# Fused embedding gather, CIN and top layers: rings of the low parts, kinds of places in a layer, and the schedule of the gathers

## The chip, the cores and the metric

One Trainium2 chip, one core. The metric is the device time of one launch in microseconds (us). TensorE, VectorE, ScalarE and GpSimd are PE, DVE, ACT and POOL in the profile, SyncE is SP.

## The reference

For 1024 rows, 39 embedding tables of 16 columns are gathered by index, then a three-layer compressed interaction network works on each of the 16 columns d by itself:

```python
e = stack([tbl_f[ids[:, f]] for f in range(39)], axis=1)      # (1024, 39, 16)
h = e
for i, (W, b) in enumerate(...):                               # W: (39 * fields of h, 128)
    z = einsum('bfd,bgd->bfgd', e, h)
    cur = relu(einsum('bfgd,fgl->bld', z, W.reshape(39, -1, 128)) + b)
    h, direct = cur[:, :64], cur[:, 64:]                       # the last layer: direct = cur
z = concatenate(directs, axis=1).sum(-1)                       # (1024, 256)
y = relu(relu(concat(z, dense_ctx) @ W_top1 + b1) @ W_top2 + b2) @ W_top3
```

## The kernel before, in words

**Work and tiles.** The batch is cut into 8 tiles of 128 rows, each tile into 4 chunks of 4 columns d (q = 0 to 3), so there are 32 chunks with 512 moving columns (128 rows by 4 d). Each chunk goes through CIN layer 0, whose products need only x, and then twice through the same loop over ten places, once for CIN layer 1 (`layer` 0 in the code, phase "L1") and once for CIN layer 2 (`layer` 1, phase "L2"). I call these two the first and the second half of a chunk. Layer 0 of the next chunk stands between them.

**A place.** VectorE multiplies a pair of x tiles (128 x 1024) with h; TensorE contracts the product with a weight pair. `KINDS` (L45) gives each place its kind:

- T: the tile and a half that remain (L685, L687), the half split by ScalarE and VectorE.
- W, whole: the product goes to `z` and TensorE takes it in fp32 (L805), no other engine takes part.
- P, split by way of GpSimd: product in `zfull` (L690), ScalarE rounds it to `zhigh` (fp32r, L543), GpSimd subtracts and gives `zlow` (L440).
- V, split by way of VectorE: product in PSUM `zp` (L694), ScalarE rounds it, VectorE itself subtracts (`low_part`, L702). There is one `zp`, so a V product can only come after the low part of the V before it.

For P and V TensorE makes four matmuls on `zhigh` (main, L811) and, three places later (`LOW_LAG`), two on `zlow` (low pass, L821). Low parts that are left over come after the last place.

**Rings.** `zhigh` and `zlow` both have 4 slots that P and V share in order of place. ScalarE may write a slot of `zhigh` when the main matmuls and the low part of the split four before are done. A low part may write `zlow` when the low pass of the split four before is done (`low_free`, L256).

**Order on the engines**, all written out by hand. VectorE (L711): products in order of place; a V's low part comes once two more products are out (`VECTOR_LAG`), or just before the next V product, or at the end of the half. After the first half it makes the products of layer 0 for the next chunk. ScalarE (L610): the high parts in order of place; in the first half `evacuate2` of the chunk before at o = 4, at its end `evacuate1`, which makes h for the second half; in the second half, behind the high part of o = 6, `evacuate0` (two writes of h, one of dir) and at q = 0 the relu of the top layer, at o = 7 `dup_copy` (xdup). At q = 2 of a tile the first half also holds three `copy_rows` at o = 2, 4, 6, and the first of them waits until all 39 gathers of the next tile have landed:

```python
if k == 0:
    act.wait_ge(gathered, gathers(bt + 1))
```

GpSimd (L472): per half its four low parts with the sums over chunks between them, and behind them a slice of gathers (`gather_part`, L465), one indirect DMA for each field. The slices stand in `GATHER`: a tile's gathers run from the second half of q = 2 two tiles before to the second half of q = 1 of the tile before. The first gather waits for the indices and for the copies of the tile before. SP loads the x tiles, the shifted tiles for layer 0 (1792 KB a chunk) and, at the end of q = 1, behind a wait for the gathers, the indices of the tile after next.

Of the kernel before, what the change touches and what calls it, by code (L numbers as in the profile page):

```python
# [7 lines left out]
FP32R = mybir.dt.float32r  # L8
# [4 lines left out]
B, F, D = 1024, 39, 16  # L13
# [3 lines left out]
N = 512  # L17
DQ = N // BT
CPB = D // DQ
# [22 lines left out]


ORDER = (9, 8, 0, 1, 2, 3, 4, 5, 6, 7)
KINDS = ("TPVPPVPWVW", "TPVPPVPWVW")  # L45
QUAD_ORDER = (4, 0, 1, 2, 3)
WHOLE_RING = 2
POOL_RING = 4
SPLIT_RING = 4


def places(kinds):

    return tuple((layer, o) for layer in range(2) for o in range(XPAIRS) if KINDS[layer][o] in kinds)


SPLIT = places("PV")
# [12 lines left out]
COL_W3 = COL_BT2 + M_TOP2 // 128  # L70
COLS = COL_W3 + M_TOP2 // 128
ADDS = CPB - 1
GATHER = (0, 5, 11, 16, 22, 27, 34, F)
GATHERED_AHEAD = 3
EARLY = 30
VECTOR_LAG = 2
LOW_LAG = 3
# [21 lines left out]
def build(nc, dense_t, ids, tables, w0_fwd, w0_rev, w1, w2,  # L99
          wt1, wt2, columns, ident, x_dram, out):  # L100
    with ExitStack() as ctx:
        def sb(name, shape, dt=FP32):
            return ctx.enter_context(nc.sbuf_tensor(name, shape, dt))

        def psum(name, shape, dt=FP32):
            return ctx.enter_context(nc.psum_tensor(name, shape, dt))
# [13 lines left out]
        whigh = sb("whigh", [128, len(SPLIT), 2, L], FP32R)  # L120
# [19 lines left out]
        ztile = sb("ztile", [128, N])  # L140
        zfull = sb("zfull", [128, POOL_RING, 2, N])
        zhigh = sb("zhigh", [128, SPLIT_RING, 2, N], FP32R)
        zlow = sb("zlow", [128, SPLIT_RING, 2, N], FP32R)
        zlast = sb("zlast", [128, N], FP32R)

        cyclic = z[:, 0:1, :, :].rearrange("p s t n -> p (s t n)")[:, 0:DQ * CYCLES * F].rearrange(
# [15 lines left out]
        zp = psum("zp", [128, 2, N])  # L162
# [52 lines left out]
        def mains(s, phase, g, last=False):  # L215

            off = {"L1": 0, "L0": XPAIRS, "L2": XPAIRS if last else XPAIRS + G0}[phase]
            return G0 + GROUPS * s + off + g + 1
# [5 lines left out]
        class Group:  # L224
# [3 lines left out]
            def __init__(self, s, q, layer, o, last=False):  # L228
                self.layer, self.o, self.kind = layer, o, KINDS[layer][o]
                ref = s if isinstance(s, int) else CPB + q  # L230
                lap = 0 if isinstance(s, int) else s - ref

                def counted(kinds):
                    of = places(kinds)
                    first = len(of) * ref + sum(place < (layer, o) for place in of)
                    return first, first + 1 + len(of) * lap

                def main_of(kinds, nth):
                    of = places(kinds)
                    if nth < 0:  # L240
                        return 0
                    layer_, o_ = of[nth % len(of)]
                    return mains(nth // len(of), ("L1", "L2")[layer_], o_) + GROUPS * lap

                self.main = mains(s, ("L1", "L2")[layer], o, last)
                self.tile_free = 0 if isinstance(s, int) and s + layer == 0 else (
                    mains(s, "L1", 0) if layer else mains(s - 1, "L2", 0))
                if self.kind == "W":
                    nth, self.whole = counted("W")
                    self.slot = nth % WHOLE_RING  # L250
                    self.slot_free = main_of("W", nth - WHOLE_RING)
                elif self.kind in "PV":
                    nth, self.split = counted("PV")
                    self.slot = nth % SPLIT_RING
                    self.high_free = main_of("PV", nth - SPLIT_RING)
                    self.low_free = self.split - SPLIT_RING  # L256
                    pool, self.pool_done = counted("P")
                    vector, self.vector_done = counted("V")
                    self.pool_slot = pool % POOL_RING

                    self.pool_before = self.vector_before = 0
                    if nth >= SPLIT_RING:
                        before = places("PV")[(nth - SPLIT_RING) % len(SPLIT)]
                        lap_ = (nth - SPLIT_RING) // len(SPLIT)
                        kind_ = KINDS[before[0]][before[1]]
                        of = places(kind_)
                        n = len(of) * lap_ + of.index(before) + 1 + len(of) * lap
                        if kind_ == "P":
                            self.pool_before = n
                        else:  # L270
                            self.vector_before = n

        for of_, ring_ in (("W", WHOLE_RING), ("PV", SPLIT_RING), ("P", POOL_RING)):
            assert CPB * len(places(of_)) % ring_ == 0

        def wait_past(eng, sem, n):

            if not isinstance(n, int) or n > 0:
                eng.wait_ge(sem, n)
# [17 lines left out]
        def more(bt):  # L297

            return not isinstance(bt, int) or bt < NBT - 1

        def tile_after_next(bt):

            return not isinstance(bt, int) or bt < NBT - 2
# [5 lines left out]
        def copies(bt):  # L309

            return COPIES * (bt + 1) - (COPIES - SPT)
# [13 lines left out]
        def first_tile(bt):  # L325
            return isinstance(bt, int) and bt == 0
# [81 lines left out]
        def _(pool):  # L408
            def gather(bt, f0, f1):
                if f0 == 0:  # L410
                    pool.wait_ge(idx_in, 16 * (bt + 1))
                    wait_past(pool, copied, copies(bt) - COPIES)
                    if not isinstance(bt, int):

                        pool.sem_inc(gather_turns)
                for f in range(f0, f1):
                    pool.indirect_dma_start(  # L417
                        out=emb[:, f * D:(f + 1) * D], out_offset=None, in_=tables[f],
                        in_offset=bass.IndirectOffsetOnAxis(ap=idx[:, f:f + 1], axis=0),
                    ).then_inc(early_gathered if first_tile(bt) and f < EARLY else gathered, 16)  # L420
# [16 lines left out]
            def low_part(grp):  # L437
                pool.wait_ge(high_ready, grp.split)
                wait_past(pool, low_done, grp.low_free)
                pool.tensor_tensor(zlow[:, grp.slot, :, :], zfull[:, grp.pool_slot, :, :],  # L440
                                   zhigh[:, grp.slot, :, :].bitcast(FP32), ALU.subtract).then_inc(pool_low, 1)

            def sum_second(bt, q, s):
# [19 lines left out]
                    fold(bt, 0, sum01, sum01_done)  # L463

            def gather_part(bt, q, layer):  # L465
                part = (2 * (q - 2) + layer - 1) if q >= 2 else GATHERED_AHEAD + 2 * q + layer
                if part >= 0:
                    tile = bt + 2 if q >= 2 else bt + 1
                    if tile_after_next(bt) if q >= 2 else more(bt):
                        gather(tile, GATHER[part], GATHER[part + 1])  # L470

            def step(bt, q, last):  # L472
                s = bt * CPB + q
                for layer in range(2):
                    done = 0
                    for o in range(XPAIRS):
                        if KINDS[layer][o] != "P":
                            continue
# [7 lines left out]

            gather(0, 0, F)
            pool.wait_ge(cyclic_made, CYCLES)
            gather(1, 0, GATHER[GATHERED_AHEAD])
            steps(pool, step)  # L490

        @block.scalar
# [155 lines left out]
        def _(dve):  # L648
# [50 lines left out]
            def low_part(grp):  # L699
                dve.wait_ge(high_ready, grp.split)  # L700
                wait_past(dve, low_done, grp.low_free)
                dve.tensor_tensor(zlow[:, grp.slot, :, :], zp[:, :, :],  # L702
                                  zhigh[:, grp.slot, :, :].bitcast(FP32), ALU.subtract).then_inc(vector_low, 1)

            def low_half(s, layer):
# [66 lines left out]
        def _(pe):  # L772
# [41 lines left out]
            def low_pass(bank, grp):  # L814
                k = SPLIT.index((grp.layer, grp.o))
                if grp.kind == "P":
                    pe.wait_ge(pool_low, grp.pool_done)
                else:
                    pe.wait_ge(vector_low, grp.vector_done)
                for i in range(2):  # L820
                    ins = pe.matmul(bank, whigh[:, k, i, :], zlow[:, grp.slot, i, :], start=False,  # L821
                                    stop=(grp.o == LAST_SPLIT[grp.layer] and i == 1))
                ins.then_inc(low_done, 1)

# [96 lines left out]
            for m in range(M_TOP1 // 128):  # L921
                pe.matmul(top_bank(0, m, True), wt1_sb[:, 1, m * 128:(m + 1) * 128], feat[:, 1, :],
                          start=False, stop=True).then_inc(top_sum[0], 1)
            for m in range(M_TOP2 // 128):
                for k in range(M_TOP1 // 128):
                    pe.wait_ge(top_ready[0], NBT + k)
                    ins = pe.matmul(top_bank(1, m, True), wt2_sb[:, k, m * 128:(m + 1) * 128], t1[:, k, :],
                                    start=(k == 0), stop=(k == M_TOP1 // 128 - 1))
                ins.then_inc(top_sum[1], 1)
            for k in range(M_TOP2 // 128):  # L930
                pe.wait_ge(top_ready[1], NBT + k)
                ins = pe.matmul(top[0:1, 0, :], cols_sb[:, COL_W3 + k:COL_W3 + k + 1], t2[:, k, :],
                                start=(k == 0), stop=(k == M_TOP2 // 128 - 1))
# [47 lines left out]
```

## Time and profile before

| | |
|---|---|
| time of 3 runs | median 1362.77 us (1362.3 to 1364.1) |
| the profiled execution's own time | 1366.7 us |
| its span, first to last instruction | 1364.9 us |
| PE, DVE, POOL, ACT busy | 1228.6, 1161.6, 981.9, 712.2 us (90, 85, 72, 52%) |
| mean granted TensorE clock | 0.975 |
| gathers | 312 indirect DMAs, mean 951 ns of GpSimd each |
| DMA | 245.97 MB, mean 180 GB/s |

Span and time differ by what lies around the first and last instruction. All rows come from this one execution. Engines overlap, so a busy share alone names no bound: the waits and the chain of work do.

### The profile page before, as it was taken

To read this page: it belongs to the slowest core of one execution; us is meant where nothing else is said; L and a number is where in the kernel's file an instruction comes from. 1 tells how busy PE (TensorE), PEld (TensorE's weight loads), DVE (VectorE), ACT (ScalarE), POOL (GpSimd) and SP (SyncE) were. 2 spreads that over 40 slices of the span, in tenths; PEclk is the share of its full clock that TensorE was granted. 3 is DMA by queue.
4 is the path that set the end of the run, shared out by engine and by line. 5 is a ranking of instruction groups with operands and counts; after the bars stand their busy time and mean duration, and the time that the engine had idled before them with its cause. 6 is when DMAs were issued, how large, how long until landed. Compare 5 with 4: busy or idle time off the path is not lost.

```text
span 1364.9 us, 15882 instructions
## 1 busy us (share of the span) xinstructions
PE 1228.6 (90%) x4412; PEld 799.4 (59%) x4412; DVE 1161.6 (85%) x1097; ACT 712.2 (52%) x877; POOL 981.9 (72%) x649
## 2 busy tenths in 40 slices
PE   0389799998998989998999989999899998999997
PEld 0245566665665656665666666666566665666665
DVE  2189799997998779999799979999799997999995
ACT  0245655554555455555555565555455646555553
POOL 7678768884886848986689776888488875564663
PEclk9989899998999989999999989999899998999998
DMA  6265666553666435666455556655366663555640
GB/s 162 55 220 197 214 220 205 177 188 106 216 222 222 150 106 191 218 221 223 136 189 181 179 201 220 201 177 180 109 220 221 223 220 108 185 192 178 220 154 1
DMA packets 116267, 245.97 MB, mean 180 GB/s; under 512 B 11314, under 2 KB 23587, under 8 KB 112260
## 3 DMA queue, kind: packets, MB, share of 16 engines
q1 hardware_dynamic: 99364, 238.40, 50.1%
q0 software_dynamic: 9984, 2.58, 2.6%
q10 hardware_dynamic: 6880, 4.53, 1.3%
q8 instruction: 18, 0.29, 0.1%
q14 instruction: 21, 0.17, 0.0%
HBM read 232.68 MB, written 12.78 MB: 180 GB/s over the span
## 4 chain that ended last, share of the span: by engine, by line
PE 45%; DVE 22%; issue 14%; ACT 8%; DMA 5%; POOL 5%; DVEq 1%; ACTq 1%; POOLq 0%; SPq 0%
PE acc L811 15%; PE acc L805 10%; PE acc L821 9%; DVE zfull L690 9%; PE acc L793 7%; ACT zhigh L543 4%; DVE zlow L702 4%; POOL emb L417 4%; DMA emb<-in_tbl,idx 4%; DVE zp L694 4%; ACT h L552 2%; DVE zlast L708 2%; DVE zp L687 2%; POOL zlow L440 1%; DVE ztile L685 1%
## 5 line engine op out<-in xcount | busy, mean ns | idle before, releaser
L440 POOL TENSOR_TENSOR zlow<-zfull,zhigh 128x1024 fp32r<-128x1024 f32 x256 | 609.9, 2397 | 265.1 <-ACT zhigh L543 234.4
L811 PE MATMUL acc<-zhigh,whigh 128*128 128x512 f32 x896 | 399.9, 446 | 65.5 <-ACT zhigh L543 64.4
L417 POOL DMA_INDIRECT emb<-in_tbl,idx x312 | 296.7, 951 | 101.3 <-issue 80.5
L811 PE MATMUL acc<-zhigh,wlow 128*128 128x512 f32 x896 | 362.8, 405 | 0.0
L821 PE MATMUL acc<-zlow,whigh 128*128 128x512 f32 x896 | 321.4, 452 | 5.0 <-POOL zlow L440 5.0
L543 ACT ACTIVATE zhigh<-zp 128x1024 fp32r<-128x1024 f32 x192 | 196.6, 1024 | 213.9 <-DVE zp L694 165.9
L690 DVE TENSOR_TENSOR zfull<-xb,h 128x1024 f32<-128x1024 f32 x256 | 305.9, 1215 | 2.0
L543 ACT ACTIVATE zhigh<-zfull 128x1024 fp32r<-128x1024 f32 x256 | 270.8, 1058 | 62.1 <-DVE zfull L690 48.3
L702 DVE TENSOR_TENSOR zlow<-zp,zhigh 128x1024 fp32r<-128x1024 f32 x192 | 234.2, 1220 | 78.3 <-PE acc L821 54.0
L811 PEld LDWEIGHTS acc<-zhigh,whigh 128*128 128x128 f32 x896 | 175.2, 196 | 159.7 <-ACT zhigh L543 117.5
L694 DVE TENSOR_TENSOR zp<-xb,h 128x1024 f32<-128x1024 f32 x192 | 235.9, 1229 | 12.0
L805 PE MATMUL acc<-z,w_sb 128*128 128x512 f32 x512 | 240.3, 592 | 0.0
L821 PEld LDWEIGHTS acc<-zlow,whigh 128*128 128x128 f32 x896 | 170.7, 191 | 95.4 <-issue 52.1
L811 PEld LDWEIGHTS acc<-zhigh,wlow 128*128 128x128 f32 x896 | 175.7, 196 | 42.4 <-issue 10.8
L793 PE MATMUL acc<-z,w_sb 117*128 117x512 f32 (+1 forms) x448 | 197.9, 592 | 2.9 <-DVE z L676 2.9
L552 ACT ACTIVATE h<-acc,cols_sb 64x512 f32<-64x512 f32 x128 | 83.2, 650 | 170.4 <-PE acc L821 157.7
L697 DVE TENSOR_TENSOR z<-xb,h 128x1024 f32<-128x1024 f32 x128 | 155.3, 1213 | 0.0
L793 PEld LDWEIGHTS acc<-z,w_sb 117*128 117x128 f32 (+1 forms) x448 | 84.6, 189 | 98.3 <-issue 91.6
L805 PEld LDWEIGHTS acc<-z,w_sb 128*128 128x128 f32 x512 | 96.5, 188 | 71.9 <-issue 61.5
L676 DVE TENSOR_TENSOR z<-z,dup 117x1536 f32<-117x1536 f32 (+1 forms) x93 | 124.1, 1387 | 5.0 <-DMA z<-x_dram 5.0
L549 ACT ACTIVATE zlast<-zp 128x512 fp32r<-128x512 f32 x64 | 38.2, 597 | 106.4 <-DVE zp L687 106.4
L685 DVE TENSOR_TENSOR ztile<-xb,h 128x512 f32<-128x512 f32 x64 | 43.7, 682 | 44.9 <-ACT h L552 38.1
(84 smaller groups left out, 641.5 us busy)
## 6 DMA issues: line engine op xcount, KB each, us to landing
xb<-x_dram SPq DMA_DIRECT2D x128, 1024.0 KB, 6.5
z<-x_dram SPq DMA_DIRECT2D x31, 1792.0 KB, 9.5
xb<-x_dram SPq DMA_DIRECT2D x32, 768.0 KB, 4.4
x_dram<-xdup SPq DMA_DIRECT2D x32, 390.0 KB
xb<-x_dram SPq DMA_DIRECT2D x64, 128.0 KB, 4.5
emb<-in_tbl,idx POOLq DMA_INDIRECT x312, 4.6
xb<-in_w ACTq DMA_DIRECT2D x14, 128.0 KB
wt_sb<-in_wt ACTq DMA_DIRECT2D x2, 512.0 KB
```

The costliest lines, as they stand in the source:

```text
L417: pool.indirect_dma_start(out=emb[:, f * D:(f + 1) * D], out_offset=None, in_=tables[f], in_offset=bass.IndirectOffsetOnAxis(ap=idx[:, f:f ...
L440: pool.tensor_tensor(zlow[:, grp.slot, :, :], zfull[:, grp.pool_slot, :, :], zhigh[:, grp.slot, :, :].bitcast(FP32), ALU.subtract).then_in ...
L543: act.activation(zhigh[:, grp.slot, :, :], src, ACT.Copy).then_inc(high_ready, 1)
L676: dve.tensor_tensor(tiles, tiles, dup[0:rows, :].unsqueeze(1).broadcast_to([rows, len(t), N]), ALU.mult).then_inc(z0_ready, 1)
L690: dve.tensor_tensor(zfull[:, grp.pool_slot, :, :], x, wide, ALU.mult).then_inc(full_ready, 1)
L694: dve.tensor_tensor(zp[:, :, :], x, wide, ALU.mult).then_inc(full_ready, 1)
L697: dve.tensor_tensor(z[:, grp.slot, :, :], x, wide, ALU.mult).then_inc(whole_ready, 1)
L702: dve.tensor_tensor(zlow[:, grp.slot, :, :], zp[:, :, :], zhigh[:, grp.slot, :, :].bitcast(FP32), ALU.subtract).then_inc(vector_low, 1)
L793: ins = pe.matmul(acc[:, bank, :], w0_sb[0:rows, t, :], z0[0:rows, t, :], start=(g == 0), stop=(g == G0 - 1 and i == len(layer0_tiles(g)) ...
L805: ins = pe.matmul(bank, w12_sb[:, k, i, :], z[:, grp.slot, i, :], start=False, stop=False)
L811: ins = pe.matmul(bank, part[:, k, i, :], zhigh[:, grp.slot, i, :], start=False, stop=False)
L821: ins = pe.matmul(bank, whigh[:, k, i, :], zlow[:, grp.slot, i, :], start=False, stop=(grp.o == LAST_SPLIT[grp.layer] and i == 1))
```

## The change

The third place of both layers becomes a whole pair, and P and V are laid out anew behind it, still four P, three V and two W. The rings of low parts are separate, 4 slots for GpSimd and 2 for VectorE. The gathers of a tile start half a chunk earlier, in the first half of q = 2, and end in the first half of q = 1; tile 1, gathered in part at the start, keeps slices of its own that end in the second half of q = 1. With the same rule for low parts, VectorE's order in a half is T, P, half's low, V, P, P, low V, V, P, W, low V, V, W, low V before, and T, P, half's low, W, V, P, P, low V, V, P, low V, V, W, low V after.

```diff
-KINDS = ("TPVPPVPWVW", "TPVPPVPWVW")
+KINDS = ("TPWVPPVPVW", "TPWVPPVPVW")
 SPLIT_RING = 4
+POOL_LOW_RING = 4
+VECTOR_LOW_RING = 2
-GATHER = (0, 5, 11, 16, 22, 27, 34, F)
-GATHERED_AHEAD = 3
+GATHER = (0, 6, 11, 17, 22, 28, 33, F)
+GATHER_AHEAD = 16
+GATHER_SECOND = (GATHER_AHEAD, 22, 28, 34, F)
-        zlow = sb("zlow", [128, SPLIT_RING, 2, N], FP32R)
+        zlow_pool = sb("zlow_pool", [128, POOL_LOW_RING, 2, N], FP32R)
+        zlow = sb("zlow", [128, VECTOR_LOW_RING, 2, N], FP32R)
-                    self.low_free = self.split - SPLIT_RING
+                    same, ring = (pool, POOL_LOW_RING) if self.kind == "P" else (vector, VECTOR_LOW_RING)
+                    self.low_slot = same % ring
+                    self.low_free = 0
+                    if same >= ring:
+                        of = places(self.kind)
+                        position = places("PV").index(of[(same - ring) % len(of)])
+                        self.low_free = len(SPLIT) * ((same - ring) // len(of) + lap) + position + 1
             def gather_part(bt, q, layer):
-                part = (2 * (q - 2) + layer - 1) if q >= 2 else GATHERED_AHEAD + 2 * q + layer
-                if part >= 0:
-                    tile = bt + 2 if q >= 2 else bt + 1
-                    if tile_after_next(bt) if q >= 2 else more(bt):
-                        gather(tile, GATHER[part], GATHER[part + 1])
+                part = 2 * ((q + 2) % CPB) + layer
+                if q < 2 and first_tile(bt):
+                    gather(1, GATHER_SECOND[2 * q + layer], GATHER_SECOND[2 * q + layer + 1])
+                elif q < 2 and part < len(GATHER) - 1 and more(bt):
+                    gather(bt + 1, GATHER[part], GATHER[part + 1])
+                elif q >= 2 and tile_after_next(bt):
+                    gather(bt + 2, GATHER[part], GATHER[part + 1])
-            gather(1, 0, GATHER[GATHERED_AHEAD])
+            gather(1, 0, GATHER_AHEAD)
```

The low parts on GpSimd and VectorE and the low passes on TensorE use the new buffers and slots. The constants for evacuations, copies and lags stay as they are.

## Rows read from the trace of the kernel before

**Rows 1.** Windows: columns are window; us; PE, PEld, DVE, ACT, POOL busy; PEclk; DMA share; GB/s.

```profile
680.98:718.66 37.68, 36.40 (x127) 23.08 (x126) 35.85 (x34) 20.74 (x24) 31.86 (x23) 1.00 0.62 204
718.66:758.02 39.36, 38.13 (x148) 25.19 (x147) 35.96 (x34) 21.88 (x28) 33.19 (x24) 1.00 0.61 197
796.45:841.41 44.96, 39.67 (x134) 25.74 (x133) 35.95 (x34) 24.41 (x30) 26.22 (x15) 0.92 0.48 162
796.45:824.94 28.49, 23.29 (x76) 15.21 (x75) 20.02 (x19) 13.46 (x18) 14.56 (x9) 0.88 0.31 105
```

**Rows 2.** Waits of the whole span: engine, line, released by; us in total, times, longest.

```profile
DVE zlow L702 <- PE acc L821: 54.0, 21, 6.4
...
ACT rows L520 <- DMA emb<-in_tbl,idx: 43.9, 8, 7.2
```

**Rows 3.** Chain of waits into the last stall at q = 2: start, us, what.

```profile
1118.10 0.46 PE acc L821 x2
1118.55 1.72 PE acc L805 x4
1120.27 0.93 PE acc L821 x4
...
1121.34 6.45 DMA emb<-in_tbl,idx
```

**Rows 4.** Timelines of GpSimd and ScalarE at another q = 2: start, us, operation [idle before].

```profile
800.47 0.95 POOL L417 DMA_INDIRECT emb<-in_tbl,idx  x1 [0.30 <-PE acc L821]
...
807.21 1.26 ACT L520 ACTIVATE rows<-emb 128x624 f32<-128x624 f32 x1 [5.08 <-DMA emb<-in_tbl,idx]
```

**Rows 5.** Timeline of VectorE, chunk 680.98 to 718.66.

```profile
689.00 1.23 DVE L694 TENSOR_TENSOR zp<-xb,h 128x1024 f32<-128x1024 f32 x1
...
702.20 0.69 DVE L685 TENSOR_TENSOR ztile<-xb,h 128x512 f32<-128x512 f32 x1 [0.85 <-ACT h L552]
...
710.22 1.23 DVE L694 TENSOR_TENSOR zp<-xb,h 128x1024 f32<-128x1024 f32 x1
711.36 1.21 DVE L690 TENSOR_TENSOR zfull<-xb,h 128x1024 f32<-128x1024 f32 x1
...
713.62 1.22 DVE L702 TENSOR_TENSOR zlow<-zp,zhigh 128x1024 fp32r<-128x1024 f32 x1
714.87 1.23 DVE L694 TENSOR_TENSOR zp<-xb,h 128x1024 f32<-128x1024 f32 x1
...
717.52 1.23 DVE L702 TENSOR_TENSOR zlow<-zp,zhigh 128x1024 fp32r<-128x1024 f32 x1 [0.30 <-ACT zhigh L543]
```

**Rows 6.** Timeline of TensorE, the same chunk, first half, place 5.

```profile
691.49 0.50 PE L811 MATMUL acc<-zhigh,whigh 128*128 128x512 f32 x1 [0.31 <-ACT zhigh L543]
```

**Rows 7.** Timeline of ScalarE, the same chunk, second half.

```profile
700.74 1.33 ACT L552 ACTIVATE h<-acc,cols_sb 64x512 f32<-64x512 f32 x2 [4.66 <-PE acc L821]
...
711.63 1.03 ACT L543 ACTIVATE zhigh<-zp 128x1024 fp32r<-128x1024 f32 x1 [1.33 <-DVE zp L694]
712.75 1.06 ACT L543 ACTIVATE zhigh<-zfull 128x1024 fp32r<-128x1024 f32 x1
713.84 1.32 ACT L552 ACTIVATE h<-acc,cols_sb 64x512 f32<-64x512 f32 x2
715.19 0.69 ACT L552 ACTIVATE dir<-acc,cols_sb 64x512 f32<-64x512 f32 x1
715.90 0.59 ACT L534 ACTIVATE xdup<-dup 39x512 f32<-39x512 f32 x1
716.40 1.00 ACT L543 ACTIVATE zhigh<-zp 128x1024 fp32r<-128x1024 f32 x1
```

**Rows 8.** Timeline of ScalarE, second half of a chunk q = 0: the top layer's relu.

```profile
753.63 1.14 ACT L552 ACTIVATE t<-top,cols_sb 128x128 f32<-128x128 f32 x4
```

**Rows 9.** Timeline of GpSimd: gathers, and the low parts behind them.

```profile
441.72 0.95 POOL L417 DMA_INDIRECT emb<-in_tbl,idx  x1 [7.72 <-issue]
...
725.12 7.14 POOL L440 TENSOR_TENSOR zlow<-zfull,zhigh 128x1024 fp32r<-128x1024 f32 x3
```

More of the change, by code:

```diff
@@ L271, in __init__ @@
                             self.vector_before = n
-        for of_, ring_ in (("W", WHOLE_RING), ("PV", SPLIT_RING), ("P", POOL_RING)):
+        for of_, ring_ in (("W", WHOLE_RING), ("PV", SPLIT_RING), ("P", POOL_RING), ("P", POOL_LOW_RING), ("V", VECTOR_LOW_RING)):
             assert CPB * len(places(of_)) % ring_ == 0
@@ L439, in low_part @@
                 wait_past(pool, low_done, grp.low_free)
-                pool.tensor_tensor(zlow[:, grp.slot, :, :], zfull[:, grp.pool_slot, :, :],
+                pool.tensor_tensor(zlow_pool[:, grp.low_slot, :, :], zfull[:, grp.pool_slot, :, :],
                                    zhigh[:, grp.slot, :, :].bitcast(FP32), ALU.subtract).then_inc(pool_low, 1)
@@ L701, in low_part @@
                 wait_past(dve, low_done, grp.low_free)
-                dve.tensor_tensor(zlow[:, grp.slot, :, :], zp[:, :, :],
+                dve.tensor_tensor(zlow[:, grp.low_slot, :, :], zp[:, :, :],
                                   zhigh[:, grp.slot, :, :].bitcast(FP32), ALU.subtract).then_inc(vector_low, 1)
@@ L819, in low_pass @@
                     pe.wait_ge(vector_low, grp.vector_done)
+                low = zlow_pool if grp.kind == "P" else zlow
                 for i in range(2):
-                    ins = pe.matmul(bank, whigh[:, k, i, :], zlow[:, grp.slot, i, :], start=False,
+                    ins = pe.matmul(bank, whigh[:, k, i, :], low[:, grp.low_slot, i, :], start=False,
                                     stop=(grp.o == LAST_SPLIT[grp.layer] and i == 1))
```

## The prediction

> **What bounds the kernel now.** I read the chunks as windows first. The program is 32 nearly equal chunks. A quiet one (q = 3) takes 37.68 us, in which VectorE is busy 35.85 and TensorE 36.40; a chunk q = 0 takes 39.36; one at q = 2 takes 44.96, and of that 28.49 is its first half, at a lower clock (0.88) with TensorE busy for only 23.29 [rows 1]. So two engines are close to full in a quiet chunk, and one chunk in four has a hole.
>
> The waits name the hole: ScalarE's copies of the gathered rows waited for the gathers 43.9 us in 8 times [rows 2]. Seven are the tiles 0 to 6, the eighth is the start. The chain into the last of them runs through a gather's transfer of 6.45 us [rows 3]. In the timeline the last gather is issued at 800.47, the slice having begun only behind GpSimd's low parts, and the copy starts at 807.21 after 5.08 idle [rows 4]. ScalarE is in order, so the high parts behind the copy come late, and VectorE's low part and TensorE with them.
>
> The timelines of a quiet chunk show the cycle. Call the start of a half's T product on VectorE 0. The first half, from 680.98 [rows 1] to 702.20, is 21.22 long: V at place 5 is multiplied at 689.00 (8.02), its main matmuls start at 691.49, so 2.49 later [rows 5, 6], and then TensorE runs without a gap until ScalarE takes the result at 700.74 and VectorE starts the second half 1.46 later [rows 5, 7]. The second half is 16.46 (37.68 less 21.22): VectorE runs almost solidly, and the last V is rounded by ScalarE just in time, at 716.40 for a product at 714.87 [rows 5, 7]. VectorE's instructions start 1.14 apart (710.22 to 711.36), 1.25 after a low part (713.62 to 714.87), and the next half starts 1.14 after the last low part (717.52) [rows 5].
>
> **The gathers.** They are as many as before, 11 in the two slices of a chunk at most. At q = 2 the last slice now ends in the first half of q = 1. GpSimd reaches its slice after its four low parts and sum, near 17.7 in a half of 21.4; six gathers of 0.95 + 0.30 [rows 4] end 3.8 us into the second half, and 6.5 for landing [rows 3] leaves some 10 us until ScalarE asks. The wait goes, for tiles 1 to 6. Tile 0 keeps its late slice, and so its stall.
>
> What is late next in that half? The three copies, the first 1.26 long [rows 4] and the others taken as alike, stand on ScalarE at places 2, 4, 6. Place 2 is now W, where ScalarE has no high part, so the first copy is free. The second and `evacuate2` (0.7, as dir in [rows 7]) move P at 5, then V at 6, by some 0.6, and the last V with it. I take 22.05 for that half (21.45 below, plus 0.6) against 28.49: six times -6.4 is **-38.6 us**. SP issues its index load earlier and past nothing new: it stood behind the wait for the gathers. The first gather of the next tile now follows P7's low part, which itself follows the last-but-one copies, so its wait for the copies costs at most the end of one copy.
>
> **The order of places.** VectorE's new order gives T 0, W near 3.0, V 4.3, P 5.5 and 6.6, low V 7.7, V6 8.93, P7 10.07. V6's low part has only one product in front of it. The pair V8, W9 before shows what two products give: low part at 717.52, 2.65 after the V product with a wait of 0.30 [rows 5]. V6's low part comes 2.55 after its product, without slack: about 0.25 to 0.3 lost, and as much won by W standing where a V had to await the half's low part. V8's product comes at 12.73, against 12.67 before (714.87 less 702.20) [rows 5].
>
> *First half.* TensorE used to be bound from V5. Now it waits for V8: 12.73 + 2.49 is 15.22. Behind that come V8's main 0.92, a low pass 0.46, W 1.72 and three low passes 1.39 [rows 3], 4.49 in all; then 0.28 to ScalarE (what makes the old path, with 8.97 of matmuls, meet 21.22) and 1.46 to the next T. That is 21.45 against 21.22: **+0.23**, in the 25 first halves without a stall, **+5.8 us**. TensorE's small waits at places 2 to 5 go and come back as two of 1 us before V6 and V8; they are in this sum.
>
> *Second half.* Here ScalarE decides. Before, o = 6 was P: from its high part at 712.75 the chain was high part, two h writes, dir, xdup, last V at 716.40, 3.65 long, with no high part at place 7, which was whole [rows 7]. Now o = 6 is V6 and P7 stands behind `evacuate0`. V6's high part starts at 8.93 + 1.41 (710.22 to 711.63) = 10.34. Behind it: h 1.09, dir 1.35, next 0.71, P7 1.09, xdup 0.50: V8's high part starts at 15.08, where its product would allow 14.14. The next T follows 2.26 later (716.40 to 718.66): 17.34 against 16.46, **+0.88**. VectorE has nothing to fill it with, as its last low part waits. At q = 1 the chain before was bound by the same ScalarE work, so it moves as much. Sixteen halves of q = 2, 3 and tile 0, and seven of q = 1: 23 x 0.88 = 20.2. At q = 0 the relu adds about 1.0 of ScalarE [rows 8]: 18.36 against 18.14 (39.36 less 21.22), seven times +0.2 = 1.5. Tile 7's q = 2 has no xdup: +0.5; the last half has no `evacuate0`: 0. Together **+22.2 us**. TensorE ends the half at 15.2 + 1.0 + 4.5 = 20.7, still 3.3 behind VectorE, as before.
>
> **Rings of low parts.** VectorE waited for TensorE's low passes 54.0 us in 21 times [rows 2]; seven of them, of at most 6.4 (the longest), are the stall, the rest, about 10 us, is V5 waiting for P1's low pass where the top layer delays TensorE. With VectorE's own ring a V needs only the second V before, passed long ago. This is why q = 0 loses so little above; I count it once, there. GpSimd's ring removes waits of an engine with slack: 0.
>
> **Tile 0.** Its gathers start behind a P7 that is later by 1 us or so, and ScalarE's wait now stands in front of V3's high part instead of behind V2's. So one high part more (1.06 [rows 7]) stands between the copy and V6. 1 + 1.06 and a little for handing over: **+2.2 us**.
>
> **One gather** of the 312 shows 7.72 us of idle in front of it [rows 9]. The profile does not say what it waited for. If it is a matter of the count of gathers, it is now in a slice at the end of a first half, and P1's low part of a second half has more slack. Nothing lost and all lost again are the bounds, -7 and 0, a later bad place +1; I take -2.6, nearest to the slack I see.
>
> **Sum:** -38.6 + 5.8 + 22.2 + 2.2 - 2.6 = **-11.0 us** on the execution's 1366.7, which stands 3.9 above the median: 1355.7, and on the median 1362.77 it gives **1352 us**.
>
> **The clock.** TensorE's small idle pieces grow, to about 1 us twice in a first half. The clock was 1.00 through the quiet chunks with their small gaps (0.31 is one), and lower (0.88) only in the half with a gap of 5 [rows 1, 6]; I cost it at nothing. The Trainium skill speaks against this: "TensorE: Matmul & The Clock Gate", section "A second HAM failure mode: psum-queue depth-cycling", says that frequent short idle pieces between groups of matmuls can by themselves make the clock swing. By that rule the sum would be that of the fourth rival; the trace so far does not agree with it.
>
> **Rivals.**
> - *The new order is free* (ScalarE's chain is absorbed). For: ScalarE is busy for only 20.74 of 37.68 [rows 1]. Against: it is in order and met V8 just in time before. Without +22.2 and +5.8 it gives 1352 - 28 = 1324; half absorbed, 1338. Chance 0.18.
> - *Slower: GpSimd's low parts.* ScalarE's high part for V6 also needs P1's low part, in the same slot of `zhigh`. Behind the slice of gathers of the second half P1's low part started 6.46 into the next half (725.12 less 718.66) and takes 2.38 [rows 9]; with P7 later in the half before I expect 7.0 to 9.4, against V6 at 10.34. Beyond 0.9 of delay each us costs one in the 24 or so halves behind a slice. At 1.4 it eats the gain, at 2 us it is +26: 1378. For: P7's high part is the late one. Against: the slack. Chance 0.11.
> - *The stall stays* (a first gather or copy held up by something else at q = 2, so the change does not do what it says): +38.6, 1391. Chance 0.03.
> - *The clock falls once in each chunk.* The stall's half ran at 0.88 for 28.49 us, which is 3.4 us of full-speed time [rows 1]; 25 times 3.4 is 85: 1437. Chance 0.03.
>
> **Numbers.** My forecast has 0.65, from -4.4 (the odd gather free) and half a term of the second half (-11) to half as much more (+11): 1338 to 1363. About 0.2% (2.7 us) is what a measurement of this kernel can tell from no change. Faster 0.78 (most of the forecast, all of the first rival), same 0.07 (edges of the forecast and of the second), slower 0.15. The range 1333 to 1365 leaves out the first rival's far end and most of the last three.
>
> **What would show it.** Copies at L520 waiting for gathers once or twice, not 8 times; chunks q = 2 near 39.5. VectorE's last low part (L702) waiting for ScalarE about 1.1 in second halves, and a second half of 17.3. A first half of 21.4 with TensorE waiting before V6 and V8. No VectorE wait on L821 outside a stall. Wrong if second halves stay at 16.5, if GpSimd's P1 low part ends after 10 in a first half, or if the clock falls in quiet chunks.

## The result, and the profile after

The changed kernel takes **1340.16 us** (median of 4 runs, 1339.45 to 1341.29) against 1362.53 for the kernel before in the same comparison: ratio 0.9835, 95% interval 0.9818 to 0.9852, 22.4 us faster. The forecast was 1352, 10.5 us faster; the direction was right and the size half of what came.

The page after, its heads and its groups for the low parts and the gathers:

```profile
span 1338.6 us, 15880 instructions
## 1 busy us (share of the span) xinstructions
PE 1212.8 (91%) x4412; PEld 783.8 (59%) x4412; DVE 1159.3 (87%) x1097; ACT 705.9 (53%) x877; POOL 983.1 (73%) x649
...
L451 POOL TENSOR_TENSOR zlow_pool<-zfull,zhigh 128x1024 fp32r<-128x1024 f32 x256 | 611.3, 2400 | 242.5 <-ACT zhigh L556 241.5
L428 POOL DMA_INDIRECT emb<-in_tbl,idx x312 | 296.9, 952 | 97.1 <-issue 83.1
```

The work is the same, and so is the mean length of GpSimd's low parts (2397 and 2400 ns); what went is waiting. The windows after, in the order of [rows 1]: a chunk q = 3, then q = 0, then q = 2, and the first half of that q = 2.

```profile
664.05:702.88 38.83, 36.43 (x127) 22.99 (x127) 35.85 (x34) 20.62 (x24) 32.57 (x23) 1.00 0.60 196
702.88:742.63 39.75, 38.44 (x150) 25.59 (x150) 35.86 (x35) 21.52 (x28) 32.39 (x23) 1.00 0.57 191
...
782.00:821.11 39.11, 37.17 (x131) 23.13 (x131) 35.85 (x34) 24.33 (x30) 27.38 (x17) 1.00 0.55 189
782.00:803.78 21.78, 21.02 (x75) 12.93 (x75) 19.92 (x20) 13.49 (x18) 14.60 (x9) 1.00 0.37 134
```

So q = 2 fell from 44.96 to 39.11, with the clock at 1.00 throughout, and the quiet chunk **grew** from 37.68 to 38.83, q = 0 from 39.36 to 39.75. The waits after, against [rows 2]:

```profile
DVE zlow L715 <- ACT zhigh L556: 57.3, 89, 5.8
...
ACT rows L533 <- DMA emb<-in_tbl,idx: 15.1, 2, 7.9
...
DVE zlow L715 <- PE acc L835: 6.5, 5, 1.6
```

The wait of the copies is down from 8 times to 2 (the start and tile 0), the wait of VectorE's low parts for low passes from 54.0 to 6.5 us, and a wait of the low parts for ScalarE, 57.3 us in 89 times, has come up from 23.9 us in 43. I call a pair by its kind and its place, so V6 is the V product of place 6. VectorE and ScalarE in a second half whose T product is at 685.55 (in the half of [rows 5] and [rows 7] it is at 702.20):

```profile
695.64 1.22 DVE L703 TENSOR_TENSOR zfull<-xb,h 128x1024 f32<-128x1024 f32 x1
697.07 1.23 DVE L715 TENSOR_TENSOR zlow<-zp,zhigh 128x1024 fp32r<-128x1024 f32 x1 [0.21 <-ACT zhigh L556]
698.33 1.23 DVE L707 TENSOR_TENSOR zp<-xb,h 128x1024 f32<-128x1024 f32 x1
699.47 1.21 DVE L710 TENSOR_TENSOR z<-xb,h 128x1024 f32<-128x1024 f32 x1
701.74 1.22 DVE L715 TENSOR_TENSOR zlow<-zp,zhigh 128x1024 fp32r<-128x1024 f32 x1 [1.06 <-ACT zhigh L556]
702.88 0.68 DVE L698 TENSOR_TENSOR ztile<-xb,h 128x512 f32<-128x512 f32 x1
```

```profile
695.92 1.03 ACT L556 ACTIVATE zhigh<-zp 128x1024 fp32r<-128x1024 f32 x1 [1.33 <-DVE zp L707]
696.98 1.33 ACT L565 ACTIVATE h<-acc,cols_sb 64x512 f32<-64x512 f32 x2
698.33 0.68 ACT L565 ACTIVATE dir<-acc,cols_sb 64x512 f32<-64x512 f32 x1
699.04 1.06 ACT L556 ACTIVATE zhigh<-zfull 128x1024 fp32r<-128x1024 f32 x1
700.12 0.59 ACT L547 ACTIVATE xdup<-dup 39x512 f32<-39x512 f32 x1
700.62 1.01 ACT L556 ACTIVATE zhigh<-zp 128x1024 fp32r<-128x1024 f32 x1
```

V6's high part starts 10.37 after T, V8's 15.07 after T (forecast 10.34 and 15.08). Between them ScalarE never stops, and VectorE, done with W9, waits 1.06 for it.

TensorE's two idle pieces of a quiet first half (it begins at 664.05), before V6 and before V8:

```profile
675.49 0.50 PE L824 MATMUL acc<-zhigh,whigh 128*128 128x512 f32 x1 [0.55 <-ACT zhigh L556]
...
679.30 0.50 PE L824 MATMUL acc<-zhigh,whigh 128*128 128x512 f32 x1 [0.79 <-ACT zhigh L556]
```

### The profile page after: what moved, and what is told of

The parts are those of the page before. It is cut to its first block and busy times, and to the rows that moved or that the text cites. A ratio compares the mean times of both kernels' runs of the same rounds, so it can differ in the third digit from the quotient of the medians.

```text
span 1338.6 us, 15880 instructions
## 1 busy us (share of the span) xinstructions
PE 1212.8 (91%) x4412; PEld 783.8 (59%) x4412; DVE 1159.3 (87%) x1097; ACT 705.9 (53%) x877; POOL 983.1 (73%) x649
## 5 line engine op out<-in xcount | busy, mean ns | idle before, releaser
L451 POOL TENSOR_TENSOR zlow_pool<-zfull,zhigh 128x1024 fp32r<-128x1024 f32 x256 | 611.3, 2400 | 242.5 <-ACT zhigh L556 241.5
L824 PE MATMUL acc<-zhigh,whigh 128*128 128x512 f32 x896 | 392.6, 438 | 61.7 <-ACT zhigh L556 61.5
L824 PE MATMUL acc<-zhigh,wlow 128*128 128x512 f32 x896 | 353.5, 395 | 0.0
L715 DVE TENSOR_TENSOR zlow<-zp,zhigh 128x1024 fp32r<-128x1024 f32 x192 | 234.6, 1222 | 65.3 <-ACT zhigh L556 57.3
L824 PEld LDWEIGHTS acc<-zhigh,whigh 128*128 128x128 f32 x896 | 169.0, 189 | 156.7 <-ACT zhigh L556 113.6
L824 PEld LDWEIGHTS acc<-zhigh,wlow 128*128 128x128 f32 x896 | 169.6, 189 | 41.9 <-issue 13.2
L835 PE MATMUL acc<-zlow_pool,whigh 128*128 128x512 f32 x512 | 159.9, 394 | 0.4 <-POOL zlow_pool L451 0.4
L835 PE MATMUL acc<-zlow,whigh 128*128 128x512 f32 x384 | 145.1, 459 | 0.0
L835 PEld LDWEIGHTS acc<-zlow_pool,whigh 128*128 128x128 f32 x512 | 96.0, 188 | 23.8 <-POOL zlow_pool L451 2.0
L835 PEld LDWEIGHTS acc<-zlow,whigh 128*128 128x128 f32 x384 | 72.4, 189 | 41.5 <-issue 30.6
```

The source lines that it names most:

```text
L451: pool.tensor_tensor(zlow_pool[:, grp.low_slot, :, :], zfull[:, grp.pool_slot, :, :], zhigh[:, grp.slot, :, :].bitcast(FP32), ALU.subtract ...
L715: dve.tensor_tensor(zlow[:, grp.low_slot, :, :], zp[:, :, :], zhigh[:, grp.slot, :, :].bitcast(FP32), ALU.subtract).then_inc(vector_low, 1)
L824: ins = pe.matmul(bank, part[:, k, i, :], zhigh[:, grp.slot, i, :], start=False, stop=False)
L835: ins = pe.matmul(bank, whigh[:, k, i, :], low[:, grp.low_slot, i, :], start=False, stop=(grp.o == LAST_SPLIT[grp.layer] and i == 1))
```

## The experiments

To compare runs I take the starts of the T products on VectorE, which cut each trace into first and second halves; in halves without a stall they mostly repeat to 0.05 us over the middle tiles, 1 to 5. In the table, in us for these tiles, three things are left out: tile 2's first half of q = 1 in the kernels with the old gathers, which holds the odd gather (see below), its second half of q = 0 in rings_gathers (17.8), and tile 1 in the first halves of q = 2 with the new gathers, where most kernels take 0.2 to 0.3 more. The row of before covers both its profiles.

| kernel | time | first half, q = 2 | other first halves | second half q = 0 | q = 1 | q = 2, 3 |
|---|---|---|---|---|---|---|
| before | 1362.5 | 28.0 to 28.6 | 21.2 | 18.1 | 17.2 | 16.5 |
| gathers_only | 1320.1 | 22.5 | 21.2 | 18.1 | 17.2 | 16.5 |
| rings_only | 1350.6 | 26.8 to 28.5 | 21.2 to 21.4 | 17.5 | 17.1 | 16.5 |
| kinds_only | 1398.4 | 28.5 to 29.2 | 21.5 | 18.9 | 18.0 | 17.4 |
| rings_gathers | 1316.3 | 22.6 | 21.2 to 21.4 | 17.5 | 17.1 | 16.5 |
| gathers_kinds | 1350.3 | 21.8 | 21.5 | 18.9 | 18.0 | 17.4 |
| changed (all three) | 1340.2 | 21.8 | 21.5 | 18.2 | 17.8 | 17.3 |
| dup_later | 1328.8 | 21.8 | 21.5 to 21.9 | 17.7 | 17.4 | 16.9 |
| all_later | 1316.5 | 21.8 | 21.5 to 22.3 | 17.4 | 16.5 | 16.5 |
| rg_later | 1305.4 | 22.6 | 21.2 to 21.5 | 16.4 | 16.4 | 16.4 |
| rg_later_tile0 | 1299.2 | 22.6 | 21.2 to 21.5 | 16.4 | 16.4 | 16.4 |

**One part at a time.** gathers_only: before with the new `GATHER`, `GATHER_AHEAD`, `GATHER_SECOND` and `gather_part`, and nothing else.

> The kernel before with only the new slices of gathers; order of places and the shared ring of low parts stay. Theory A (the terms add, and the new order is a loss that the change carries along): second halves stay at 16.5 (q = 2, 3), 17.2 (q = 1), 18.1 (q = 0), first halves at 21.2, the first half of q = 2 falls from 28.5 to about 22; 6 x -6.4 us, about 1323 us, faster than the whole change (1340). Theory B (the new order is needed for the gain, because it keeps a high part out of place 2, where the first copy stands): the first half of q = 2 stays above 24 and the time comes out at 1337 or more.

1320.1, ratio 0.9679 (0.9663 to 0.9695). Theory A is borne out: no second half moved, and the first half of q = 2 stands at 22.5 with the clock at 1.00.

```profile
768.91:791.40 22.49, 21.37 (x76) 13.29 (x75) 20.02 (x19) 13.45 (x18) 15.46 (x10) 1.00 0.41 134
791.40:807.88 16.48, 16.37 (x60) 10.52 (x58) 15.94 (x15) 10.96 (x13) 12.62 (x7) 1.00 0.73 259
```

A grain of theory B is in it: with the new order as well (gathers_kinds) that half is 21.8, so here the order, with its free place for the first copy, gains six times 0.7 us. The 24 to 35 that it costs below are net of this where the new gathers are in.

kinds_only:

```diff
-KINDS = ("TPVPPVPWVW", "TPVPPVPWVW")
+KINDS = ("TPWVPPVPVW", "TPWVPPVPVW")
```

> The kernel before with only the new order of places; gathers and the shared ring of low parts as before. Theory A: the seven stalls at q = 2 stay, second halves grow by 0.85 as ScalarE converts one more high part between the writes of h and the last V, first halves by 0.2 to 0.3: +20 to +25 us, about 1384 us. Theory B (the order is neutral or a gain by itself): within 5 us of 1362.5.

1398.4, ratio 1.0252 (1.0232 to 1.0272): the order alone is a loss of 35 us, more than the 20 to 25 expected. Part of the rest is the shared ring. By the runs below, the order costs 24 with the new gathers and rings of its own, and 6 more with the shared ring. The last 4 to 5 are accounted for by the six first halves of q = 2: with the new gathers the order shortens them by 4.3 in all, but with the stall in them they are 1.3 longer than in the first profile of before. VectorE's waits in a second half q = 0 and in a quiet one of this kernel:

```profile
770.70 1.23 DVE L702 TENSOR_TENSOR zlow<-zp,zhigh 128x1024 fp32r<-128x1024 f32 x1 [2.64 <-PE acc L821]
...
860.27 1.23 DVE L702 TENSOR_TENSOR zlow<-zp,zhigh 128x1024 fp32r<-128x1024 f32 x1 [1.16 <-PE acc L821]
```

V6's low part waits for P1's low pass (2.64), and V8's for a low pass too, here the last to come, just behind ScalarE.

rings_only (the changed kernel with the old order and the old gathers):

> The kernel before with only the separate rings of low parts. Theory A: the waits of VectorE's low parts for TensorE's low passes go, except in the stalls, and only the second halves of q = 0 get shorter, by about 0.65: -4.5 us, about 1358 us. Rival (rings hide nothing, since ScalarE sets these halves anyway): 1362.5, no difference.

1350.6, ratio 0.9904 (0.9887 to 0.9921): -13 where -4.5 was expected. The seven second halves of q = 0 give the 0.6 each (4.7 in all), those of q = 1 0.9 together. Against the first profile of before, 4.4 us of the rest lie in the stalled first halves (27.8 on the mean, against 28.5), and the half with the odd gather gives 1.4. Before, a low part in five of these halves waited 6.0 to 6.4 for a low pass:

```profile
493.57 1.23 DVE L702 TENSOR_TENSOR zlow<-zp,zhigh 128x1024 fp32r<-128x1024 f32 x1 [6.41 <-PE acc L821]
```

In rings_only this wait is left in one of them, whose length did not change (28.5), while the other four lost 0.3 to 1.7. So the wait was a link of the recovery from the stall, though how much of it goes through differs from tile to tile and isn't explained. I had counted that wait to the stall and gave the rings none of it. The medians give 13.1; by the profiles the span fell by 13.1 against the first of before and by 8.4 against the second (3.8 of it in the six stalled halves), so the places of some 5 us are uncertain.

rings_gathers (the changed kernel with the old `KINDS`):

> The changed kernel with the old order of places: new slices of gathers and separate rings. Theory A: as the gathers alone, and the second half of q = 0 loses its wait for a low pass (1.63 us in the trace of before), of which ScalarE's relu of the top layer leaves 0.65: 7 x -0.65, about 1318 us. Theory B: 1337 or more.

1316.3, ratio 0.9662 (0.9642 to 0.9682), as theory A has it. With the changed kernel this isolates the order: 1340.2 less 1316.3 is **+23.9 us** that the change carries along.

gathers_kinds (the new gathers and order, the shared ring):

> The kernel before with the new gathers and the new order of places, but the shared ring of low parts: the changed kernel without its separate rings. In the runs with the old gathers the new order cost 35 us with the shared ring; with separate rings and new gathers it cost 24. If the 11 us between are the rings (V6's and V8's low parts then wait for the low passes of the P three or four before), this kernel comes out near 1320 + 35 = 1355 us, and VectorE waits for TensorE's low passes in most halves. If they are only the old stall's, near 1344.

1350.3, between the two figures of 1355 and 1344. VectorE waits for low passes 55.5 us in 40 times. The rings are worth 10 us under the new order (1350.3 to 1340.2) and 4 under the old (1320.1 to 1316.3).

```profile
DVE zlow L705 <- PE acc L824: 55.5, 40, 2.8
```

**What sets the second half.** dup_later:

```diff
-DUP_AT = 7
+DUP_AT = 8
```

> The changed kernel with only the copy of xdup moved from place 7 to place 8, behind the last V's high part. Theory A (ScalarE's chain from V6's high part to V8's sets the second half): every second half that has the copy gets 0.5 us shorter (17.33 to 16.84, 17.84 to 17.34, 18.21 to 17.71), 29 of them, about 1326 us. Rival (TensorE, or VectorE by itself, sets the second half): unchanged, 1340 us.

1328.8, ratio 0.9752 (0.9736 to 0.9769). In the middle tiles each second half fell by 0.46 to 0.48, that is by the copy; first halves of q = 0 took 0.4 back, 2.3 us in all, which the forecast of 1326 left out. ScalarE, half from 797.63:

```profile
808.00 1.03 ACT L556 ACTIVATE zhigh<-zp 128x1024 fp32r<-128x1024 f32 x1 [1.25 <-DVE zp L707]
809.05 1.33 ACT L565 ACTIVATE h<-acc,cols_sb 64x512 f32<-64x512 f32 x2
810.40 0.69 ACT L565 ACTIVATE dir<-acc,cols_sb 64x512 f32<-64x512 f32 x1
811.11 1.06 ACT L556 ACTIVATE zhigh<-zfull 128x1024 fp32r<-128x1024 f32 x1
812.19 1.03 ACT L556 ACTIVATE zhigh<-zp 128x1024 fp32r<-128x1024 f32 x1
```

V8's high part is at 14.56 of the half instead of 15.07. The chain through ScalarE is shown; the rival, TensorE or VectorE by itself, is out.

all_later: the dir write split off `evacuate0`, and moved with xdup and the relus behind V8's high part:

```diff
-TOP_ACT_AT = ((0, "L2", 6), (1, "L2", 7), (2, "L1", 4))
+TOP_ACT_AT = ((0, "L2", 8), (1, "L2", 8), (2, "L1", 4))
-DUP_AT = 7
+DUP_AT = 8
+DIR_AT = 8
...
+                    if o == DIR_AT and not last:
+                        direct0((bt, q + 1) if q < CPB - 1 else (bt + 1, 0))
                     if o == DUP_AT and two_more(bt, q):
```

> The changed kernel with xdup, the dir write of evacuate0 and the relus of the top layer all behind the last V's high part. Theory A: V8's high part is bound by its product again, second halves of q = 2 and 3 fall to 16.4, those of q = 0 and 1 too unless TensorE, with 38.1 and 37.9 us of work in these chunks, now sets them: 25 to 35 us less, 1305 to 1315 us. Rival: as for the copy alone, unchanged at 1340.

1316.5, ratio 0.9663 (0.9647 to 0.9679): 24 less, just short of the range. Second halves of q = 1, 2, 3 are at 16.5. First halves of q = 0 grew from 21.5 to 22.3, and there GpSimd's low parts are at work: with less time behind the slice of gathers, the first ends 9.9 after T and the last 19.5, where they ended 9.1 and 18.7 in the changed kernel. The forecast's slower rival had the engine but another link: ScalarE's high part of V6 still starts at 10.4, and TensorE is what waits, with its low pass for the last of GpSimd's parts. TensorE's idle pieces in such a half, which begins at 690.65:

```profile
700.59 0.74 PE L843 MATMUL acc<-zlow_pool,whigh 128*128 128x512 f32 x2 [0.44 <-POOL zlow_pool L452]
705.90 0.51 PE L832 MATMUL acc<-zhigh,whigh 128*128 128x512 f32 x1 [0.78 <-ACT zhigh L557]
710.20 0.74 PE L843 MATMUL acc<-zlow_pool,whigh 128*128 128x512 f32 x2 [0.47 <-POOL zlow_pool L452]
```

rg_later: the same three moves on rings_gathers.

> Old order of places with the new gathers and rings (measured 1316 us), and the same three operations of ScalarE behind the last V's high part. Theory A: here ScalarE was just in time at q = 2 and 3, so only q = 0 (17.5) and q = 1 (17.1) can gain, down to where TensorE sets the chunk: 5 to 9 us, about 1309 us. Rival (the order of places makes no difference once ScalarE's chain is short): as all_later to within 2 us.

1305.4, ratio 0.9577 (0.9561 to 0.9593). 10.8 better than rings_gathers, more than the 5 to 9 expected: q = 0 and 1 fell to 16.4, with TensorE busy in 16.39 of 16.39 us, and the first half behind took back only 0.3. The rival falls: with ScalarE's chain short, the old order is still 11 us ahead of the new.

```profile
684.83:706.33 21.50, 20.38 (x70) 12.55 (x69) 19.93 (x19) 9.85 (x13) 19.21 (x16) 1.00 0.51 157
706.33:722.72 16.39, 16.39 (x75) 11.78 (x74) 15.94 (x16) 11.02 (x13) 14.91 (x10) 1.00 0.75 247
```

**Tile 0's stall.** rg_later_tile0:

```diff
-GATHER_SECOND = (GATHER_AHEAD, 22, 28, 34, F)
+GATHER_SECOND = (GATHER_AHEAD, 24, 31, F, F)
```

> The kernel of rg_later with the remaining 23 gathers of tile 1 in three slices of 8, 7 and 8, so that the last ends in the first half of q = 1. Theory: the stall of tile 0 at q = 2 (27.9 against 21.2 or so) goes, less about 2 us in which the longer slices delay GpSimd's first low part: 4 to 5 us less than rg_later. Rival (longer slices cost as much as the stall): no difference.

**1299.15 us**, ratio 0.9532 (0.9516 to 0.9548), 6.3 less than rg_later and the best of all. The forecast was 4 to 5. That half is 22.09 where rg_later has 28.46 and a clock of 0.88; the 2 us set against it did not come, as the longer slices cost nothing that shows.

```profile
146.25:168.34 22.09, 20.37 (x70) 12.62 (x69) 19.93 (x19) 13.30 (x18) 15.32 (x10) 1.00 0.46 155
```

**The odd gather.** extra10: the changed kernel with, ahead of all gathers (`EXTRA` is 10),

```diff
+            for _ in range(EXTRA):
+                pool.indirect_dma_start(
+                    out=emb[:, 0:D], out_offset=None, in_=tables[0],
+                    in_offset=bass.IndirectOffsetOnAxis(ap=idx[:, 0:1], axis=0)).then_inc(extra, 16)
+                pool.wait_ge(extra, 16 * (_ + 1))
```

> The changed kernel with ten more indirect gathers at the start, each awaited (into columns that the first gather writes again). In all traces so far the 144th gather of the run, and it alone, has a long idle before it (3 to 8 us). If it is a matter of the count, the idle now stands before the 134th gather of the kernel's own 312, at the end of a first half q = 3, some 45 us earlier in the program than before; if it is a matter of the place in the program, before its own 144th as in the changed kernel. The start gets longer by some 20 to 40 us.

1378.7 in one run, the start 38 us longer. The idle stayed with the kernel's own 144th gather, now the 154th of the run. So it is not the count of gathers issued. GpSimd in kinds_only, then in extra10:

```profile
443.25 0.94 POOL L417 DMA_INDIRECT emb<-in_tbl,idx  x1 [0.30 <-issue]
451.69 0.94 POOL L417 DMA_INDIRECT emb<-in_tbl,idx  x1 [7.50 <-issue]
```

```profile
453.97 0.94 POOL L430 DMA_INDIRECT emb<-in_tbl,idx  x1 [3.16 <-issue]
455.22 0.94 POOL L430 DMA_INDIRECT emb<-in_tbl,idx  x1 [0.30 <-issue]
```

before_again: the kernel before, unchanged.

> The kernel before once more, for a second profile. Its first profile is of an execution of 1366.7 us, 4 above the median, and the spans of the two profiles differ by 26.3 where the medians differ by 22.4. Expected: the same halves in every quiet chunk to 0.05 us, the long idle again before the 144th gather, and any difference in the stalled halves and at the start.

1362.04, span 1360.2. Quiet halves repeat to 0.03, the odd idle (7.67) stands before the 144th gather again. The 4.7 us between the two profiles of before lie in the start (1.1), the first half of chunk 0 (1.7), tile 0's stall (1.4) and the other stalls (0.6). Against this second profile the span falls by 21.6, close to the medians' 22.4, so I use it below.

## Why the prediction was right or wrong, point by point

The forecast had the direction and the parts, but of the change it had only half, -11.0 for -21.6 us of the span. The term that was mis-sized most is "One gather", taken at -2.6 where -6.9 came; the next is the second halves, at +22.2 where +18.2 came.

| term | forecast | measured, changed less before_again |
|---|---|---|
| six first halves of q = 2 | -38.6 | -39.9 |
| other first halves | +5.8 | +5.2 |
| second halves | +22.2 | +18.2 |
| tile 0, first half of q = 2 | +2.2 | +0.9 |
| the odd gather | -2.6 | -6.9 |
| before the first T | 0 | +0.9 |
| sum | -11.0 | -21.6 |

The half with the odd gather fell by 6.65. It is split here into +0.25, as its neighbours grew, and -6.9.

**The gathers.** Right: half 22.05 forecast, 21.8 measured, and gathers_only shows it alone. The clock in [rows 1] had told part of it: the stalled half ran at 0.88, the mended one at 1.00.

**The order of places.** Right in mechanism and nearly in size: the first half to 0.05 us (21.45 and 21.5), the second at q = 2 and 3 to 0.02 (17.34 and 17.33 to 17.34). TensorE's two idle pieces before V6 and V8 are there, 0.55 and 0.79 long where I had about 1. The term for the second halves was 4 us too large. Of these, 2.1 lie at q = 1, which I took as +0.88 each and which measured +0.62 in the middle tiles; 1.1 at q = 0 (+0.4 us in all for +1.5); 0.4 in the last half. I had called q = 1 bound by ScalarE before; its second half also had a wait of 0.75 for P1's low pass, and the rings, which removed it, gave 0.1 of the 0.26. Most of what is left is on ScalarE: from the start of xdup over two relus to V8's high part took 1.13 in rings_gathers (609.00 to 610.13) and 1.00 in the changed kernel (621.67 to 622.66).

**The step that failed most** is "One gather", taken at -2.6 "nearest to the slack I see". It gave back all of its 6.9, which was the edge of the bounds: the half with it went from 28.14 to 21.49, and gathers_only shows the same 6.9 by itself. The windows of that half, in the first profile of before and in the changed kernel:

```profile
430.30:458.45 28.15, 22.88 (x72) 14.45 (x71) 20.03 (x20) 9.67 (x12) 17.86 (x13) 0.88 0.32 107
```

```profile
428.56:450.05 21.49, 20.27 (x72) 13.08 (x71) 19.92 (x19) 9.67 (x12) 18.78 (x14) 1.00 0.46 144
```

Before, it was an eighth stall, nearly as long as the seven of q = 2 and at the same clock of 0.88; the forecast did not read the length of this half. Two things were off in the term. Its idle itself fell from 7.7 to 3.1 us, and what was left fitted in GpSimd's slack at the start of the second half of q = 0 (18.21 there, as in the other tiles; with the old order, in rings_gathers, it costs 0.3). Every kernel with the old gathers has 7.5 to 8.5 there, every one with the new 3.1 to 3.3. With the 4 us of the second halves this is most of the error of 10.6; the stalls and tile 0 add 1.3 each. The clause "a matter of the count" falls with extra10.

**Rings.** The rows were read wrong here: of the 54.0 us that VectorE waited for low passes, not seven waits but five are in the stalls of q = 2 (31.2 us), 5.4 lie in the half with the odd gather, 11.9 at q = 0 and 5.8 at q = 1, where I had seen none. The place was right (second halves of q = 0) and so was the 0.6 there; not seen was that the rings also shorten a recovery from a stall, and that the new order needs them more than the old (10 us against 4).

**The rivals.** "The new order is free" is refuted: it costs 35 us by itself, 30 with the new gathers, 24 with the rings too, and 11 even with ScalarE's queue cleared (all_later against rg_later). That is where the gain of the gathers went: they bring 43.6 us, the rings 3.8 more, and the order takes 23.9 back, by the profiles 24.0 in the second halves, while in the first halves the 4.9 gained at q = 2 and the 5.3 lost elsewhere cancel. The slower rival, GpSimd's low parts, did not decide here: behind a slice P1's low part ran from 6.7 to 9.1 at q = 0, for 7.0 to 9.4 forecast. In all_later GpSimd did cost 0.8 in each first half of q = 0, by way of TensorE's low pass for its last part and not of V6's high part. The stall did not stay, except in tile 0. The clock did not fall in quiet chunks: it is 1.00 in all of them, with idle pieces of about 0.5 and 0.8 in a first half and of 1.1 in a second. It fell in tile 0's stall, where TensorE had been idle for 6.0 us, and in the last half. So what the page of the Trainium skill "TensorE: Matmul & The Clock Gate", section "A second HAM failure mode: psum-queue depth-cycling", says of short idle pieces did not come about here.

**The lower edge.** 1352 less 4.4 less 11 is 1337, not 1338; nothing hangs on it.

## What to carry to other kernels

Run a change of several parts one part at a time before keeping it: here the reorder cost 24 us and hid inside a gain. Where an in-order engine serves two others, write out its queue between two deadlines; work that nobody awaits soon (a copy, an evacuation for a sum) belongs behind the last item with a deadline, and was worth 11 to 24 us. And look at the first and last tiles by themselves: the special slices of tile 0 kept a stall of 6.4 us that one line removed.

## What was not expected of the hardware

One indirect gather in 312, always the kernel's 144th (the 27th field of tile 3), is preceded by a long idle of GpSimd, in all thirteen traces: 7.5 to 8.5 us where its slice runs in a first half of q = 1, 3.1 to 3.3 where it runs in a second half of q = 0. Ten gathers more in front of it did not move it to another. A small one of 0.5 to 1.0 stands before the 257th in eleven of them. In the first case SP's load of 1792 KB is in flight (issued at 432.11 in the trace of before, the idle runs from 434.0 to 441.7), which may be why it lasts longer. The DMA queues that load instructions moved nothing between 425 and 445 in that trace, so it isn't a load of instructions that the profile records. What GpSimd waits for was not tried.
